# A Mamba stage on one core: the state's C rows fetched by DMA, two PSUM banks for B, the short convolution as matmuls with diagonal weights, last columns kept by GpSimd, dt and u made earlier

## The chip, the cores and the metric

The kernel runs on one core of a Trainium2 chip. The metric is the time on the device in microseconds (us), lower is better. The program is one launch with several stages one after the other: a Mamba layer, two feed-forward layers, attention, and a mixture of experts. The change touches the Mamba stage alone.

## The reference, cut to what matters

There are 4096 tokens of width 256; inside the layer the width is DI = 512, with DS = 16 states for each of the 512 channels. All arithmetic is float32.

```python
xz = einsum('bld,ed->ble', x, in_proj_w)              # 256 -> 1024
xs, z = split(xz, 2)
xs = silu(causal depthwise convolution of 4 taps (xs) + conv_b)
x_dbl = einsum('bld,ed->ble', xs, x_proj_w)           # 512 -> 16 (dt_r) + 16 (B) + 16 (C)
dt = softplus(dt_r @ dt_proj_w.T + dt_proj_b)         # 16 -> 512
dA = exp(dt[..., None] * A); dBx = dt[..., None] * Bm[:, :, None, :] * xs[..., None]
# over the tokens:  h = dA_t * h + dBx_t ;  y = sum over the 16 states of h * C_t
y = (ys + D * xs) * silu(z)
return einsum('bld,ed->ble', y, out_proj_w)           # 512 -> 256
```

## The kernel before, in words

Channels lie on the 128 partitions, in 4 groups called m; tokens lie in the free dimension, in 8 chunks of CH = 512. A chunk has 32 steps k. Step k treats state `k % 16` of two groups m: 0 and 1 in steps 0 to 15, 2 and 3 in steps 16 to 31. For one step:

- TensorE copies row B (and row C) of the state to all partitions: a matmul of `bc3` (B and C, each split into three bf16 parts) with a 0/1 matrix `spread` into the one PSUM bank `B` (and the one bank `C`), lines 505 and 507.
- ScalarE makes dA with two exponentials (line 306, `decay`), copies C from PSUM to `crep` in SBUF (line 327), and keeps the last column of h in `h_end` (line 320, `keep_end`).
- VectorE multiplies u = dt * xs with B into the PSUM tile `dBx` (line 404, 1024 wide), then runs two scans of 512 (line 410), which are the recurrence over the tokens.
- GpSimd multiplies h with C in place (line 217), after `h_end` is kept.
- TensorE adds that product to `Y` in PSUM with the identity as weights (line 520, `add_up`).

`dA`, `h` and `crep` are rings of NR = 4 steps. While chunk i goes through its steps, the preparation of chunk i + 1 is laid between them: `pre(k, ...)` names at which step k each engine does a piece of it, behind `state(k)` and `post(k)`. The pieces are: norm and transposes; projection into two PSUM banks `W` (line 452, two groups m at a time); the convolution on VectorE (lines 366 to 373, at k = 11 and 15); silu; the projection to B, C and dt_r (line 487, k = 20); B and C split on VectorE (lines 383 to 389, k = 22); the dt projection (line 499); softplus through Abs, Exp and Ln on ScalarE, and its last operation, line 395 on VectorE, as the first thing of the next chunk (`begin`), with u made by GpSimd (line 228) right after it. `post` holds the work on a chunk's result: the gate (lines 420 and 426) for the first half of the channels at k = 17, for the second half at k = 1 of the next chunk; the out projection (line 543) at k = 2 and its addition to X (line 438) at k = 4.

Every engine has its own instruction stream in the order of this code; semaphores tie them together. `wait_past(eng, sem, value)` is a wait that is left out where the value is not positive. Chunks 1 to 6 lie in a hardware loop of two chunks a pass.

## Time and profile before

| | |
|---|---|
| median of 3 runs | 5695.57 us (5686.56 to 5702.28) |
| the profiled execution's own time | 5692.58 us |
| its span in the trace | 5690.8 us |
| VectorE (DVE) busy | 4838.8 us, 85% |
| TensorE (PE) busy | 4587.3 us, 81% |
| ScalarE (ACT) busy | 3680.8 us, 65% |
| GpSimd (POOL) busy | 1277.9 us, 22% |

A row of the timeline gives the start and the length of an instruction or a run of equal ones in us, the engine, the line of the kernel, the operation, output and inputs, the number of instructions (x), and in brackets how long the engine sat idle before it and what released it. A float32 matmul stands in the trace as two MATMUL records. Records of an engine can overlap by some hundredths of a microsecond, so the pace is read from start to start.

### The profile page before, as it was taken

To read this page: it belongs to the slowest core of one execution; us is meant where nothing else is said; L and a number is where in the kernel's file an instruction comes from. 1 tells how busy PE (TensorE), PEld (TensorE's weight loads), DVE (VectorE), ACT (ScalarE), POOL (GpSimd) and SP (SyncE) were. 2 spreads that over 40 slices of the span, in tenths; PEclk is the share of its full clock that TensorE was granted. 3 is DMA by queue.
4 is the path that set the end of the run, shared out by engine and by line. 5 is a ranking of instruction groups with operands and counts; after the bars stand their busy time and mean duration, and the time that the engine had idled before them with its cause. 6 is when DMAs were issued, how large, how long until landed. Compare 5 with 4: busy or idle time off the path is not lost. (4 is left out here: it accounts for less than half of the span.)

```text
span 5690.8 us, 85460 instructions
## 1 busy us (share of the span) xinstructions
PE 4587.3 (81%) x21250; PEld 2143.5 (38%) x21250; DVE 4838.8 (85%) x8291; ACT 3680.8 (65%) x8896; POOL 1277.9 (22%) x1594
## 2 busy tenths in 40 slices
PE   5777777776878899989899898989989992369996
PEld 2322333223565333323333333333333320258885
DVE  5888888886655699999999999999999996677777
ACT  4555555553243499989899998999989991123331
POOL 2555454553300111111111111111111113200100
PEclk8888888889989799999999999999999996589998
DMA  1000000000001301101011101011010101000000
GB/s 54 1 0 1 0 0 0 0 0 32 23 6 34 78 1 14 14 13 14 4 14 14 15 12 15 3 15 14 12 15 3 14 3 34 0 17 11 14 8 30
DMA packets 113929, 78.84 MB, mean 14 GB/s; under 512 B 73059, under 2 KB 109414, under 8 KB 109942
## 3 DMA queue, kind: packets, MB, share of 16 engines
q1 hardware_dynamic: 112774, 73.81, 6.6%
q8 instruction: 174, 2.85, 0.2%
q14 instruction: 261, 2.14, 0.1%
q10 hardware_dynamic: 720, 0.05, 0.0%
HBM read 52.86 MB, written 20.97 MB: 13 GB/s over the span
## 5 line engine op out<-in xcount | busy, mean ns | idle before, releaser
L1449 DVE TENSOR_REDUCE a_neg_c<-a_S 128x1 f32<-128x512 f32 x4096 | 2492.3, 681 | 62.1 <-PE a_S L1499 55.0
L1423 ACT ACTIVATE a_S<-a_S,a_neg_c 128x512 f32<-128x512 f32 (+3 forms) x2304 | 1525.8, 667 | 100.5 <-DVE a_neg_c L1449 97.3
L1499 PE MATMUL a_S<-a_k,a_q 96*128 96x512 bf16 x4096 | 1291.0, 394 | 242.3 <-ACT a_S L1423 160.2
L1433 ACT ACTIVATE a_prob<-a_B 128x512 f32<-128x512 f32 (+3 forms) x2304 | 1322.0, 601 | 155.3 <-PE a_B L1513 153.9
L1513 PE MATMUL a_B<-a_q,a_k 99*128 99x512 bf16 (+3 forms) x2304 | 795.1, 367 | 63.3 <-ACT a_prob L1433 42.2
L1499 PEld LDWEIGHTS a_S<-a_k,a_q 96*128 96x128 bf16 x4096 | 344.9, 99 | 1115.9 <-ACT a_S L1423 880.3
L217 POOL TENSOR_TENSOR m_h<-m_h,m_crep 128x1024 f32<-128x1024 f32 x256 | 611.5, 2389 | 603.0 <-ACT m_h_end L320 600.4
L520 PE MATMUL m_Y<-m_h,ident 128*128 128x512 f32 x1024 | 587.3, 703 | 134.4 <-POOL m_h L217 98.5
L410 DVE TENSOR_TENSOR_SCAN m_h<-m_dA,m_h_end,m_dBx 128x512 f32<-128x512 f32 x512 | 627.7, 1268 | 15.1 <-ACT m_dA L306 4.6
L1385 POOL TENSOR_TENSOR a_prob<-a_prob,a_keep 128x128 f32<-128x128 f32 x512 | 228.4, 456 | 1724.6 <-ACT a_prob L1433 1720.3
L1423 ACT ACTIVATION_READ_ACCUMULATOR a_S<-a_S,a_neg_c 128x1 f32 x2304 | 567.3, 246 | 0.0
L1525 PE MATMUL a_zacc<-a_prob,a_vh 128*32 128x512 f32 x3584 | 491.0, 620 | 1.8
L1513 PEld LDWEIGHTS a_B<-a_q,a_k 99*128 99x128 bf16 x2304 | 223.2, 99 | 578.5 <-issue 425.3
L404 DVE TENSOR_TENSOR m_dBx<-m_u,m_B 128x1024 f32<-128x1024 f32 x256 | 314.4, 1228 | 134.1 <-PE m_B L505 87.9
L520 PEld LDWEIGHTS m_Y<-m_h,ident 128*128 128x128 f32 x1024 | 211.1, 218 | 387.0 <-issue 173.8
L306 ACT ACTIVATE m_dA<-m_dt,m_a_neg 128x512 f32<-128x512 f32 x512 | 341.7, 717 | 19.6 <-DVE m_dt L395 19.3
L320 ACT COPY m_h_end<-m_h 128x2 f32<-128x2 f32 x256 | 49.0, 191 | 424.8 <-DVE m_h L410 424.4
L1915 ACT ACTIVATE e_gate<-e_G 128x512 f32<-128x512 f32 x144 | 86.0, 597 | 322.5 <-PE e_U L1956 322.5
L505 PE MATMUL m_B<-m_bc,spread 96*128 96x512 bf16 x256 | 111.0, 434 | 215.0 <-DVE m_dBx L404 214.2
L1941 DVE SCALAR_TENSOR_TENSOR Y<-e_O,combine,Y 128x256 f32<-128x256 f32 x576 | 238.0, 475 | 0.2 <-PE e_O L1967 0.2
L1934 DVE TENSOR_TENSOR e_inter_low<-e_inter,e_inter_high 128x512 fp32r<-128x512 f32 x144 | 103.3, 717 | 107.2 <-ACT e_inter_high L1918 107.2
L327 ACT COPY m_crep<-m_C 128x512 f32<-128x512 f32 x256 | 149.4, 584 | 39.8 <-PE m_C L507 39.5
(305 smaller groups left out, 6376.8 us busy)
## 6 DMA issues: line engine op xcount, KB each, us to landing
parts<-p_parts SPq DMA_DIRECT2D x48, 256.0 KB, 2.5
a_q<-parts SPq DMA_DIRECT2D x96, 128.0 KB, 6.4
a_k<-parts SPq DMA_DIRECT2D x96, 128.0 KB, 7.1
X<-in_L_attn_x SPq DMA_DIRECT2D x4, 1024.0 KB, 17.2
tail_x<-in_x_tiles SPq DMA_DIRECT2D x8, 512.0 KB, 4.0
z<-a_z SPq DMA_DIRECT2D x16, 256.0 KB, 4.5
o_z<-z SPq DMA_DIRECT2D x8, 512.0 KB, 3.9
out<-X SPq DMA_DIRECT2D x8, 512.0 KB, 3.0
```

The source lines that it names most:

```text
L217: nc.gpsimd.tensor_tensor(h[:, slot], h[:, slot], crep[:, slot:slot + 1, :].broadcast_to([P, HALF, CH]), ALU.mult).then_inc(g_ready, 1)
L306: last = nc.scalar.activation(dA[:, k % NR, j, :], dt[:, b, m, :], ACT.Exp, scale=a_neg[:, m, ds_of(k):ds_of(k) + 1])
L404: nc.vector.tensor_tensor(dBx[:], u[:, m0:m0 + HALF], B[:].rearrange("p (o t) -> p o t", o=1) .broadcast_to([P, HALF, CH]), ALU.mult).then ...
L410: last = nc.vector.tensor_tensor_scan(h[:, slot, j, :], dA[:, slot, j, :], dBx[:, j, :], h_end[:, ds_of(k), m:m + 1], ALU.mult, ALU.add)
L520: last = nc.tensor.matmul(Y[:, j, :], ident[:], h[:, k % NR, j, :], start=(ds_of(k) == 0), stop=(ds_of(k) == DS - 1))
L1423: nc.scalar.activation(ps, ps, ACT.Exp, bias=neg_c[:, b, i, c:c + 1], accum_out=sums_c[:, b, i, c:c + 1]).then_inc(low_summed, 1)
L1433: nc.scalar.activation(prob[:, x % RING, 0:w], ring_bank("block", x)[:, 0:w], ACT.Exp).then_inc(prob_ready, 1)
L1449: nc.vector.tensor_reduce(neg_c[:, b, i, c:c + 1], S[S_BANK[x]][:], AX.X, ALU.max, negate=True).then_inc(unit_max, 1)
L1499: nc.tensor.matmul(S[S_BANK[x]][:], q[0:QK_ROWS, b, i * P:(i + 1) * P], k[0:QK_ROWS, b, c * KC:(c + 1) * KC], start=True, stop=True).then_ ...
L1513: nc.tensor.matmul(ring_bank(kind, x)[:, 0:w], k[:, b, kb * P:(kb + 1) * P], q[:, b, g * CH:g * CH + w], start=True, stop=True).then_inc(b ...
L1525: last = nc.tensor.matmul(zacc[col:col + VW, :], vh[:, b, kb, :], prob[:, j % RING, :], start=(kb < TPC * (g + 2)), stop=False)
L1941: last = nc.vector.scalar_tensor_tensor(Y[:, tok(c, t), :], O[b][:, t, :], combine[:, tok(c, t), bass.ds(e, 1)], Y[:, tok(c, t), :], ALU.m ...
```

## The change

1. **C.** TensorE no longer spreads C. ScalarE copies B and C from PSUM to `c_sb` (new, at k = 20); SyncE writes the 16 C rows to a small tensor `c_dram` in memory (k = 24), and for every step fetches one row of 2 KB broadcast to 128 partitions into `crep` (256 KB written a step), as soon as the product of four steps ago is done.
2. **B.** B has two PSUM banks, used in turn. TensorE spreads B for step k + 2 at step k, and adds up the product of step k - 2 instead of k - 1.
3. **dBx** is made by two multiplications of 512 instead of one of 1024, and the scans wait for each half apart.
4. **The convolution** moves from VectorE to TensorE: `taps` holds a 128 x 128 diagonal matrix for each of 4 groups and 4 taps (made once at the start), and 4 float32 matmuls accumulate a group in PSUM. ScalarE reads it with the bias added; one silu over 2048 columns follows at k = 18, next to that of z.
5. **h_end** is kept by GpSimd (an addition of zero over 128 x 2) right before its product.
6. **dt and u.** The last softplus operation on VectorE moves from the next chunk's begin to k = 28; GpSimd makes the first half of u at k = 29, the second at k = 3 of the next chunk.
7. The pieces of the preparation move some steps forward, the addition to X from k = 4 to k = 3, and the split of B and C loses one operation of six. The matrix `spread` is half as large.

```diff
-        B = ctx.enter_context(nc.psum_tensor("m_B", [P, CH], F32))
-        C = ctx.enter_context(nc.psum_tensor("m_C", [P, CH], F32))
+        B = [ctx.enter_context(nc.psum_tensor(f"m_B{b}", [P, CH], F32)) for b in range(2)]
...
+                def pre(k, c, b):
+                    if k == 24:
+                        sp.wait_ge(dtr_ready, c + 1)
+                        sp.dma_start(c_dram[b], c_sb[DS:, b]).then_inc(c_stored, 16)
+
+                def begin(i, b):
+                    sp.wait_ge(c_stored, 16 * (i + 1))
+
+                def state(k, i, b):
+                    wait_past(sp, g_ready, i * STEPS + k - NR + 1)
+                    sp.dma_start(crep[:, k % NR], c_dram[b, ds_of(k)].partition_broadcast(P)
+                                 ).then_inc(crep_ready[k % NR], 16)
...
+                    if k == 3:
+                        product(i, b, 1)
+                    pool.wait_ge(h_ready, (i * STEPS + k + 1) * HALF)
+                    nc.gpsimd.tensor_tensor(h_end[:, ds_of(k), m:m + HALF], h[:, slot, :, CH - 1], zero[:, 0:HALF],
+                                            ALU.add).then_inc(h_kept, 1)
+                    pool.wait_ge(crep_ready[slot], (i * (STEPS // NR) + k // NR + 1) * 16)
...
+                        if k == 25:
+                            act.wait_ge(v_ready, c * ND + ND)
+                            wait_past(act, dt_ready, c)
+                            own.done(nc.scalar.activation(soft[:], dt[:, b], ACT.Abs))
+                    elif k == 26:
                         own.done(nc.scalar.activation(soft[:], soft[:], ACT.Exp, scale=-1.0))
-                    elif k == 28:
                         nc.scalar.activation(soft[:], soft[:], ACT.Ln, bias=1.0).then_inc(soft_ready, 1)
...
-                    nc.vector.tensor_tensor(dBx[:], u[:, m0:m0 + HALF], B[:].rearrange("p (o t) -> p o t", o=1)
-                                            .broadcast_to([P, HALF, CH]), ALU.mult).then_inc(b_used, 1)
-                    dve.wait_ge(b_used, i * STEPS + k + 1)
-                    dve.wait_ge(dA_ready, i * STEPS + k + 1)
+                    for j, m in enumerate(ms_of(k)):
+                        wait_past(dve, h_ready, n - HALF + j + 1)
+                        nc.vector.tensor_tensor(dBx[:, j, :], u[:, m, :], B[k % 2][:], ALU.mult).then_inc(b_used, 1)
                     wait_past(dve, g_summed, i * STEPS + k - NR + 1)
                     for j, m in enumerate(ms_of(k)):
-                        last = nc.vector.tensor_tensor_scan(h[:, slot, j, :], dA[:, slot, j, :], dBx[:, j, :],
-                                                            h_end[:, ds_of(k), m:m + 1], ALU.mult, ALU.add)
-                    last.then_inc(h_ready, 1)
+                        dve.wait_ge(b_used, n + j + 1)
+                        dve.wait_ge(dA_ready, n + j + 1)
+                        nc.vector.tensor_tensor_scan(h[:, slot, j, :], dA[:, slot, j, :], dBx[:, j, :],
+                                                     h_end[:, ds_of(k), m:m + 1], ALU.mult, ALU.add).then_inc(h_ready, 1)
...
-                    elif k == 4 and late is not None:
+                    elif k == 3 and late is not None:
...
+                def convolve(c, m):
+
+                    pe.wait_ge(taps_ready, 1)
+                    pe.wait_ge(raw_ready, c * ND + m + 1)
+                    for q in range(DC):
+                        last = nc.tensor.matmul(W[m % 2][:], taps[:, m, q, :], raw[:, m, q:q + CH],
+                                                start=(q == 0), stop=(q == DC - 1))
+                    last.then_inc(conv_ready, 1)
...
-                    if k + 1 < STEPS:
-                        spread_bc(k + 1, i, b)
-                    if k:
-                        add_up(k - 1, i)
+                    if k + 2 < STEPS:
+                        spread_b(k + 2, i, b)
+                    if k >= 2:
+                        add_up(k - 2, i)
```

TensorE's pieces for the next chunk stand after the change at k = 5 (transposes), 7 (projection of groups 0 and 1), 9 (their convolution), 11 (projection of 2 and 3), 13 (their convolution), 15 and 17 (projection of z), 19 (to B, C, dt_r), 22 and 24 (dt); before at 7, 9, none, 13, none, 16 and 18, 20, 23 and 25.

TensorE in the chunk's first steps before the change, around its first projection piece (`m_Y<-m_h` is `add_up`):

```order
L505 MATMUL m_B<-m_bc,spread 128x512 [waits m_b_used,m_bc_ready]
L507 MATMUL m_C<-m_bc,spread 128x512 [waits m_crep_ready]
L520 MATMUL m_Y<-m_h,ident 128x512 [waits m_g_ready]
L520 MATMUL m_Y<-m_h,ident 128x512
L452 MATMUL m_W<-m_xnT,w_in 128x512 [waits m_xnT_ready]
L452 MATMUL m_W<-m_xnT,w_in 128x512 x3
L505 MATMUL m_B<-m_bc,spread 128x512 [waits m_b_used,m_bc_ready]
L507 MATMUL m_C<-m_bc,spread 128x512 [waits m_crep_ready]
```

TensorE after the change at k = 9 to 11, two groups' convolution and the projection behind it:

```order
L527 MATMUL m_Y<-m_h,ident 128x512
L457 MATMUL m_W<-m_raw,m_taps 128x512 [waits m_raw_ready,m_taps_ready]
L457 MATMUL m_W<-m_raw,m_taps 128x512 x3
L457 MATMUL m_W<-m_raw,m_taps 128x512 [waits m_raw_ready,m_taps_ready]
L457 MATMUL m_W<-m_raw,m_taps 128x512 x3
L513 MATMUL m_B<-m_bc,spread 128x512 [waits m_b_used,m_bc_ready]
L527 MATMUL m_Y<-m_h,ident 128x512 [waits m_g_ready]
L527 MATMUL m_Y<-m_h,ident 128x512
L513 MATMUL m_B<-m_bc,spread 128x512 [waits m_b_used,m_bc_ready]
L527 MATMUL m_Y<-m_h,ident 128x512 [waits m_g_ready]
L448 MATMUL m_W<-m_xnT,w_in 128x512 [waits m_conv_read]
```

Each step lost its C matmul, and eight matmuls of the convolution stand between two steps, with the spread of B for two steps ahead queued behind them.

VectorE, one step before the change (the scan prints as SCALAR_TENSOR_TENSOR):

```order
L404 TENSOR_TENSOR m_dBx<-m_u,m_B 128x1024 [waits m_h_ready,m_b_spread]
L410 SCALAR_TENSOR_TENSOR m_h<-m_dA,m_h_end,m_dBx 128x512 [waits m_g_summed,m_dA_ready,m_b_used]
L410 SCALAR_TENSOR_TENSOR m_h<-m_dA,m_h_end,m_dBx 128x512
```

and after it:

```order
L402 TENSOR_TENSOR m_dBx<-m_u,m_B 128x512 [waits m_h_ready,m_b_spread]
L402 TENSOR_TENSOR m_dBx<-m_u,m_B 128x512 [waits m_h_ready]
L407 SCALAR_TENSOR_TENSOR m_h<-m_dA,m_h_end,m_dBx 128x512 [waits m_dA_ready,m_b_used,m_g_summed]
L407 SCALAR_TENSOR_TENSOR m_h<-m_dA,m_h_end,m_dBx 128x512 [waits m_dA_ready,m_b_used]
```

The wide multiplication became two, and each of the four instructions now waits for one that is not its direct forerunner.

ScalarE around softplus after the change (k = 25 to 28); before, one `decay` (two rows of m_dA) stood between the second and the third activation of m_soft, with the load of a table behind it:

```order
L322 ACTIVATE m_soft<-m_dt 128x2048 [waits m_dt_ready,m_v_ready]
L332 ACTIVATE m_dA<-m_dt,m_a_neg 128x512 [waits m_h_ready,m_s_own]
L332 ACTIVATE m_dA<-m_dt,m_a_neg 128x512
L324 ACTIVATE m_soft<-m_soft 128x2048
L325 ACT_TABLE_LOAD
L325 ACTIVATE m_soft<-m_soft 128x2048 [waits m_s_own]
L332 ACT_TABLE_LOAD
L332 ACTIVATE m_dA<-m_dt,m_a_neg 128x512 [waits m_h_ready]
```

Exp and Ln of softplus now stand back to back, between the dA of step 27 and that of step 28.

## Rows read from the trace of the kernel before

**Rows 1.** Chunk 1: busy us of PE, PEld, DVE, ACT, POOL; PE's clock.

```profile
231.44:395.23 163.79, 121.33 (x280) 49.53 (x280) 142.64 (x137) 90.68 (x162) 83.32 (x39) 0.86 0.00 1
```

**Rows 2.** Timeline: first dBx of chunk 0, of chunk 7, last scans.

```profile
75.65 1.23 DVE L404 TENSOR_TENSOR m_dBx<-m_u,m_B 128x1024 f32<-128x1024 f32 x1 [2.46 <-POOL m_u L228]
...
1214.29 1.23 DVE L404 TENSOR_TENSOR m_dBx<-m_u,m_B 128x1024 f32<-128x1024 f32 x1 [4.55 <-POOL m_u L228]
...
1347.03 2.45 DVE L410 TENSOR_TENSOR_SCAN m_h<-m_dA,m_h_end,m_dBx 128x512 f32<-128x512 f32 x2
```

**Rows 3.** Timeline of VectorE inside chunk 2.

```profile
419.51 1.23 DVE L404 TENSOR_TENSOR m_dBx<-m_u,m_B 128x1024 f32<-128x1024 f32 x1 [4.77 <-PE m_B L505]
...
423.15 1.26 DVE L438 TENSOR_TENSOR X<-m_xn,m_W 128x512 f32 x2
...
428.14 1.23 DVE L404 TENSOR_TENSOR m_dBx<-m_u,m_B 128x1024 f32<-128x1024 f32 x1
429.40 2.45 DVE L410 TENSOR_TENSOR_SCAN m_h<-m_dA,m_h_end,m_dBx 128x512 f32<-128x512 f32 x2
431.96 1.23 DVE L404 TENSOR_TENSOR m_dBx<-m_u,m_B 128x1024 f32<-128x1024 f32 x1
...
451.58 1.38 DVE L366 TENSOR_SCALAR m_W<-m_raw,conv_w 128x512 f32<-128x512 f32 x2
...
455.90 1.41 DVE L373 SCALAR_TENSOR_TENSOR m_xs<-m_raw,conv_w,m_W 128x512 f32<-128x512 f32 x2
457.22 1.22 DVE L404 TENSOR_TENSOR m_dBx<-m_u,m_B 128x1024 f32<-128x1024 f32 x1
```

**Rows 4.** Who waited for whom, VectorE in chunk 2: total, times, longest.

```profile
DVE m_dBx L404 <- PE m_B L505: 12.2, 10, 4.8
```

**Rows 5.** Timeline of VectorE: last softplus operation at two chunk starts.

```profile
388.25 2.27 DVE L395 SCALAR_TENSOR_TENSOR m_dt<-m_dt,m_soft 128x2048 f32<-128x2048 f32 x1
395.23 1.23 DVE L404 TENSOR_TENSOR m_dBx<-m_u,m_B 128x1024 f32<-128x1024 f32 x1 [4.71 <-POOL m_u L228]
...
552.75 4.25 DVE L395 SCALAR_TENSOR_TENSOR m_dt<-m_dt,m_soft 128x2048 f32<-128x2048 f32 x1 [0.61 <-issue]
```

**Rows 6.** Timeline of GpSimd beside the first of them.

```profile
388.70 4.02 POOL L217 TENSOR_TENSOR m_h<-m_h,m_crep 128x1024 f32<-128x1024 f32 x1 [1.47 <-ACT m_h_end L320]
```

**Rows 7.** Timeline of TensorE inside chunk 2.

```profile
405.55 3.78 PE L520 MATMUL m_Y<-m_h,ident 128*128 128x512 f32 x4 [4.21 <-DVE m_xs L426]
...
412.19 7.07 PE L543 MATMUL m_W<-w_out,m_xs 128*128 128x256 f32 x32
...
447.96 1.88 PE L520 MATMUL m_Y<-m_h,ident 128*128 128x512 f32 x4
449.68 0.38 PE L505 MATMUL m_B<-m_bc,spread 96*128 96x512 bf16 x1
449.90 0.38 PE L507 MATMUL m_C<-m_bc,spread 96*128 96x512 bf16 x1
...
465.53 3.60 PE L452 MATMUL m_W<-m_xnT,w_in 128*128 128x512 f32 x8
```

**Rows 8.** Busy time by stretch of 5 us; the third number from the end is TensorE's granted clock.

```profile
405.00:410.00 5.00, 4.45 (x7) 1.79 (x8) 4.83 (x13) 0.00 (x0) 2.27 (x5) 0.50 0.00 0
```

**Rows 9.** Groups by line in the Mamba stage: busy us, mean ns | idle before.

```profile
L217 POOL TENSOR_TENSOR m_h<-m_h,m_crep 128x1024 f32<-128x1024 f32 x256 | 611.5, 2389 | 603.0 <-ACT m_h_end L320 600.4 <-ACT m_crep L327 2.5
L306 ACT ACTIVATE m_dA<-m_dt,m_a_neg 128x512 f32<-128x512 f32 x512 | 341.7, 717 | 19.6 <-DVE m_dt L395 19.3
...
L300 ACT ACTIVATE m_soft<-m_soft 128x2048 f32<-128x2048 f32 x8 | 15.3, 1910 | 0.1
...
L300 ACT ACT_TABLE_LOAD x8 | 10.3, 1283 | 0.1
```

**Rows 10.** DMA issues: destination and source, count, KB each, median us to landing.

```profile
parts<-p_parts SPq DMA_DIRECT2D x48, 256.0 KB, 2.5
...
X<-in_L_attn_x SPq DMA_DIRECT2D x4, 1024.0 KB, 17.2
```

More of the change, by code:

```diff
@@ L116, in mamba @@
         a_neg = sb("m_a_neg", [P, ND, DS])
-        spread = sb("spread", [SPLIT * BC, BC, P], BF16)
+        spread = sb("spread", [SPLIT * BC, DS, P], BF16)
+        taps = sb("m_taps", [P, ND, DC, P])
         stats = sb("m_stats", [P, TPC, 6])
@@ L210, in pre, with product @@
                         own.close(LN)
-                def state(k, i, b):
-                    slot = k % NR
-                    pool.wait_ge(crep_ready, i * STEPS + k + 1)
+                    elif k == 29:
+                        product(c, b, 0)
+                def product(c, b, part):
+                    pool.wait_ge(dt_ready, c + 1)
+                    pool.wait_ge(xs_ready, c + 1)
+                    wait_past(pool, b_used, ((c - 1) * STEPS + (part + 1) * DS) * HALF if not isinstance(c, int) or c else 0)
+                    cols = slice(HALF * part, HALF * (part + 1))
+                    nc.gpsimd.tensor_tensor(u[:, cols], dt[:, b, cols], xs[:, b, cols], ALU.mult).then_inc(u_ready, 1)
+                def state(k, i, b):
+                    slot, m = k % NR, ms_of(k)[0]
+                    if k == 3:
[4 more added lines that the diff above has]
+                    pool.wait_ge(crep_ready[slot], (i * (STEPS // NR) + k // NR + 1) * 16)
                     pool.wait_ge(h_kept, i * STEPS + k + 1)
@@ L219, in state @@
                                             ALU.mult).then_inc(g_ready, 1)
[L221 to L231 removed]
+                mamba_chunks(pool, nothing, state, pre, nothing)
             @block.scalar
@@ L354, in pre @@
                         dve.wait_ge(conv_loaded, 16 * 5)
+                        dve.wait_ge(w_first, 16 * 2)
+                        for m in range(ND):
+                            for q in range(DC):
+                                last = nc.vector.tensor_scalar(taps[:, m, q, :], ident[:], conv_w[:, m, q:q + 1], None,
+                                                               ALU.mult)
+                        last.then_inc(taps_ready, 1)
                     elif k == 16 and isinstance(c, int) and c == 0:
@@ L440, in post @@
                         last.then_inc(out_added, 1)
-                mamba_chunks(dve, nothing, state, pre, post, begin)
+                mamba_chunks(dve, nothing, state, pre, post)
                 dve.wait_ge(out_added, NCH)
```

168 lines of the change are left out of this document (68 added, 100 removed).

## The prediction

> **What bounds the kernel now.** The stage is read first by stretches. From the first dBx of chunk 1 to that of chunk 2 pass 163.8 us, of which VectorE works 142.6, TensorE 121.3, ScalarE 90.7 and GpSimd 83.3 [rows 1]. VectorE sets the pace, and idles some 21 us. Chunk 0 takes 155.8 us (231.44 - 75.65), chunk 7 up to its last scan 135 [rows 1, 2]. Everything outside the Mamba stage stays.
>
> The timeline shows how a chunk's time is made. A plain step is 3.82 us from one dBx to the next (431.96 - 428.14): 1.23 for the product, 2.45 for two scans, and 0.14 of gaps, because each waits for the one just ahead of it [rows 3]. 32 steps make 122. Between them stand the convolution, 5.64 us for two groups (457.22 - 451.58), 11.3 a chunk [rows 3], and the other pieces. The waits: 12.2 us for B in chunk 2, 4.8 of it one wait behind the out projection [rows 3, 4], and 4.7 for u after the softplus operation at a chunk's start [rows 5].
>
> **What each part does to VectorE**, per chunk of the middle six:
>
> - Convolution leaves VectorE: -11.3. The split of B and C loses one of six operations of 512 columns, about as long as those of line 366 (1.38 for two): -0.7 [rows 3].
> - u is made ahead: -4.7 [rows 5]. The softplus operation still costs 2.27. GpSimd has room: a product takes 2.4 a step [rows 9], and the h_end operation before it handles 2 columns where the product handles 1024: between 0 and another 2.4, I take 0.3, so 2.7 against a step of 3.6. Then u comes 7.5 us after the dBx of step 29 (two scans 2.45, 0.3, two operations of 2.36), wanted 9.5 after it. Without this cover the 4.7 return.
> - dBx in two halves: the bounds are the row of line 438, two such products of 512 columns in 1.26 [rows 3], and nothing gained. Each instruction now waits for the one before last, which is done, so the 0.14 of gaps goes; an instruction that doesn't wait for its forerunner even starts a little before its end (the last of the convolution ends at 455.90 + 1.41 = 457.31, the next dBx starts at 457.22) [rows 3], as I expect at both edges now, 0.08 each. I take 1.26 + 2.45 - 0.16 = 3.56 a step, so -0.26 x 32 = -8.3. If each edge still costs its gap it is 3.85, a gain of 0.
> - Two B banks: spread two steps ahead, B is never waited for in a plain step: -12.2 [rows 4]; what TensorE's own queue gives back comes next.
>
> Sum: 163.8 - 11.3 - 0.7 - 4.7 - 8.3 - 12.2 = 126.6 before new waits.
>
> **TensorE** at full clock: two matmuls of line 520 take 1.72 (449.68 - 447.96), B 0.22, C 0.22 [rows 7]. A step falls from 2.16 to 1.93. A group pair's projection is 4 float32 matmuls, 3.43 by the same pace (3.60 as recorded) [rows 7]; its convolution is 8, so 6.9. In a chunk that is -7 for C and +13.7 for the convolution: some 104 us of 142, so not the bound as a whole. But it comes bunched: from k = 9 to 17 stand 6.9 + 3.4 + 6.9 + 3.4 + 3.4 = 24 us beside nine steps of 1.93, 41 in all, against 9 x 3.56 = 32 of VectorE. The slack is what two steps of lead hide. I step through it with T(k), the end of dBx(k), T(9) = 0. TensorE: state 9 to 2.1, convolution to 9.0, B(12) just in time (wanted 9.5), add_up(8) to 10.9 (scan 12 wants it at 10.7), B(13) and add_up(9) to 12.8, projection to 16.2, two steps to 20.1, second convolution to 27.0. Scan 16 was to start at 25.4; its dBx needs B(16) from 27.2, then add_up(12) is done at 29.1 and dA(16), behind ScalarE's read of the last convolution, at 28.6. VectorE loses 3.7 there, and 0.7 before. The gate behind scan 17 waits for add_up(15), which stands behind the projection of z: 3.3 more.
>
> - Addition to X at k = 3. Between T(1) and T(2) lie two scans (2.4), the gate (2.6, from two operations like line 366's and one like a dBx), norm statistics (1.8, my estimate from four operations of 256 columns) and a dBx, 7.9 in all, and TensorE works 1.9 of it: at T(2) it has been idle for 6. A like gap of 4.2 is followed by four records in 3.78 instead of 1.9, at a granted clock of 0.50, the 1.2 GHz level [rows 7, 8]. So state 2 ends at 3.9, the out projection (7.07) at 11.1 [rows 7], and VectorE, ready at 5.9, waits 5.3. Before it waited 4.8 for B at the same place: this one is moved, not gone.
> - ScalarE loses the C copy and h_end and has room as a whole, but Exp and Ln of softplus stand back to back before dA(28): 1.91 + 1.28 + 1.91 + 1.28 + 0.67 = 7.1 [rows 9], starting 5 us before scan 28 wants it (the dt projection, Abs and dA(27) come first): 1.8. At k = 20 silu costs 0.2.
>
> New waits: 5.3 + 0.7 + 3.7 + 3.3 + 0.2 + 1.8 = 15.0, so 141.6; stepping through the whole chunk gives 142.5, which I take. A middle chunk gains 21.3, six of them 128. Chunk 0 has neither the old wait of 4.8 nor the new of 5.3: 21.3 - 4.8 + 5.3 = 22. Chunk 7 has no preparation: 8.3 + 4.8 - 5.3 = 8.
>
> - The start: one silu over all groups after the z projection, and the copy of B and C, lie ahead of the first step: a table of 1.28 and a silu as long as Ln's 1.91 [rows 9] no longer under the z projection, a copy more (0.6, half of 1.2 for 1024 columns), an operation of 0.7 less: +3. The taps are made on VectorE while it waits for the first projection: 0.
>
> **C by DMA.** 256 KB a step. Slot k is free when product k - 4 ends and wanted when product k starts: 4 x 3.56 - 2.4 = 11.8 us. The nearest row moves 256 KB in 2.5 us, the farthest is 1024 KB in 17.2 [rows 10]. I take the first, since size is equal: hidden, 0. SyncE has no other work here; its store of C at k = 24 waits for nothing late.
>
> A row where GpSimd and VectorE meet: beside the softplus operation of 2.27, a product took 4.02 instead of about 2.4 [rows 5, 6, 9], and where the product was first, the softplus operation took 4.25 [rows 5]. At k = 28 it starts at the end of a scan, ahead of the product: 0 for VectorE, the 1.6 fall on GpSimd. The Trainium skill (SBUF — State Buffer, Who interferes with whom) says that a VectorE instruction with two SBUF inputs and a GpSimd instruction that reads SBUF exclude each other and that the first one issued wins. By that rule a late GpSimd would cost up to 2.0 a chunk, 16 us in all; the trace agrees with both orders.
>
> **Sum.** Against the profiled execution's own time: 5692.6 - 128 - 22 - 8 + 3 = 5537.6. The median shown (5695.57) lies 3 above the profiled execution's own time (5692.58, around a span of 5690.8), so I say 5541.
>
> **The rivals.**
>
> - *Few new waits* (7 in 100). If ScalarE and TensorE run further ahead than I step them, most of the 15 goes, at most 11 a chunk: 5541 - 8 x 11 = 5453, so 5450 to 5480. Against it: the 41 against 32 does not depend on order.
> - *TensorE slower* (6 in 100). Where VectorE splits B and C, and at the gate, TensorE sits idle some 5 us, and the clock falls as in [rows 8]: five microseconds at 1.2 GHz cost it 2.5. If the clock falls inside the bunch as well, two or three times, and the steps stay at 3.82, the stage gains 20 to 70 only: 5630 to 5678. Against it: inside the bunch TensorE never pauses.
> - *No change* (4 in 100): all of the gain returned, to within 0.3%, which is about what a measurement here can tell. A fetch of C of about 18 us would do it, as the next rival shows.
> - *Slower* (7 in 100): the fetch of C. 128 copies of one row of 2 KB stand in no row of the trace. Four slots are in flight; once landing L exceeds 11.8, a step costs (L + 2.4) / 4, one landing and one product a slot. Before, a step cost 163.8 / 32 = 5.12 with all that stands between, so from L = 18.1 on the kernel is slower; at L = 20 a step is 5.6, a chunk 179, and 8 x 15.4 = 123 give about 5815. For it: X at 17.2 [rows 10], though at four times the size and behind other loads. Against it: the row of the same size.
> - The forecast: 76 in 100.
>
> **The numbers.** The forecast's low end takes half of the new waits away (8 x 7.5 = 60), its high end the whole gain of the step's pace (8 x 8.3 = 66) and a fall of the clock a chunk (8 x 2.5 = 20): 5480 to 5630. The bounds of the fetch of C, 2.5 to 17.2 us, reach from here to no change, and all above 11.8 is left to the last two rivals. With the edges of the two neighbouring cases this holds 8 in 10. Faster by over 0.3%: 76 + 7 + 6 = 89; same 4; slower 7.
>
> **What would show it.** Right: dBx to dBx at 3.5 to 3.6 in plain steps; no wait of VectorE for GpSimd's u; addition to X waiting about 5 us for the out projection; waits for TensorE's sum or B near k = 16 and at the gate; crep landing in 2 to 4 us and no wait for it; middle chunks of about 142. Wrong: GpSimd idle until a DMA; a plain step still at 3.8; TensorE's granted clock well under 0.86 over a chunk.

## The result and the profile after

The changed kernel takes 5549.32 us (median of 4 runs, 5547.01 to 5551.86) against 5696.66 for the kernel before: a ratio of 0.974 [0.973, 0.976]. The forecast was 5541 us in a range of 5480 to 5630. The total agrees; below it two of its terms don't, and what was forecast as one stage's gain came from two places.

The page of the changed kernel: busy time and share of the span by engine; then its largest DMA group (KB each, median us to landing).

```profile
span 5548.5 us, 86198 instructions
PE 4558.4 (82%) x21250; PEld 2166.3 (39%) x21250; DVE 4717.8 (85%) x8427; ACT 3513.6 (63%) x8386; POOL 1328.3 (24%) x1850
...
m_crep<-c_states SPq DMA_DIRECT2D x256, 256.0 KB, 3.1
```

Chunks 1 and 2 by stretch, from first dBx to first dBx, columns as in [rows 1].

```profile
220.96:364.74 143.78, 116.41 (x280) 51.67 (x280) 127.85 (x152) 69.33 (x98) 89.49 (x71) 0.92 0.20 59
364.74:509.22 144.48, 114.67 (x280) 50.96 (x280) 127.93 (x152) 70.22 (x100) 90.35 (x72) 0.93 0.21 59
```

Chunk 1 was 163.8 us and is 143.8: VectorE's work fell by 15, its idle time from 21 to 16. TensorE's clock rose from 0.86 to 0.92.

Timeline of VectorE: the first dBx of chunk 0; then chunk 1, with every wait over 0.4 us in order and a plain step between the first two of them; the last scans of the stage.

```profile
83.13 1.29 DVE L402 TENSOR_TENSOR m_dBx<-m_u,m_B 128x512 f32<-128x512 f32 x2 [2.46 <-POOL m_u L238]
...
245.32 1.28 DVE L434 TENSOR_TENSOR X<-m_xn,m_W 128x512 f32 x2 [5.84 <-PE m_W L551]
...
257.16 1.27 DVE L402 TENSOR_TENSOR m_dBx<-m_u,m_B 128x512 f32<-128x512 f32 x2
258.33 2.45 DVE L407 TENSOR_TENSOR_SCAN m_h<-m_dA,m_h_end,m_dBx 128x512 f32<-128x512 f32 x2
260.69 1.27 DVE L402 TENSOR_TENSOR m_dBx<-m_u,m_B 128x512 f32<-128x512 f32 x2
...
293.17 1.29 DVE L402 TENSOR_TENSOR m_dBx<-m_u,m_B 128x512 f32<-128x512 f32 x2 [2.97 <-PE m_B L513]
294.95 2.45 DVE L407 TENSOR_TENSOR_SCAN m_h<-m_dA,m_h_end,m_dBx 128x512 f32<-128x512 f32 x2 [0.48 <-ACT m_dA L332]
...
304.04 1.41 DVE L416 SCALAR_TENSOR_TENSOR m_Y<-m_xs,skip_d,m_Y 128x512 f32<-128x512 f32 x2 [3.10 <-PE m_Y L527]
...
349.56 2.45 DVE L407 TENSOR_TENSOR_SCAN m_h<-m_dA,m_h_end,m_dBx 128x512 f32<-128x512 f32 x2 [2.21 <-ACT m_dA L332]
...
1215.74 2.44 DVE L407 TENSOR_TENSOR_SCAN m_h<-m_dA,m_h_end,m_dBx 128x512 f32<-128x512 f32 x2
```

Who waited for whom, VectorE in chunk 1 (total, times, longest):

```profile
DVE X L434 <- PE m_W L551: 5.8, 1, 5.8
DVE m_h L407 <- ACT m_dA L332: 3.4, 4, 2.2
DVE m_dBx L402 <- PE m_B L513: 3.2, 2, 3.0
DVE m_Y L416 <- PE m_Y L527: 3.1, 1, 3.1
```

A plain step went from 3.82 [rows 3] to 3.53 us (260.69 - 257.16), and the convolution and the wait for u are gone from VectorE. The waits come to 15.5 us in place of the 16.9 of [rows 4, 5], and are other ones: the addition to X (before it B waited there, 4.77 in [rows 3]), B(16), the gate, dA(28). The last scans end at 1218.2 instead of 1349.5 [rows 2]: 131 us of the 142 by which the span shrank. The other 11 lie where no code changed (below).

Over the whole stage VectorE waited about as long after the change as before, 120 against 123 us. Before, 87.9 were for B and 28.9 for u; now 40.0 stand at the addition to X, 26.5 at the gate, 25.9 before scans for dA, and 23.3 for B. What the stage gained is VectorE's own work and its gaps.

The sizes used below are "the stage": from the start of the first scan to that of the last. It is 1270.1 us before (76.91 to 1347.03) and 1131.4 after (84.33 to 1215.74). The expectations count it to some 1.5 us more (1133 for 1131.4); only differences are used. Each stage figure comes from one traced execution of its kernel.

### The profile page after: what moved, and what is told of

It is laid out like the page before. It is cut to its first block and busy times, and to the rows that moved or that the text cites. A ratio compares the mean times of both kernels' runs of the same rounds, so it can differ in the third digit from the quotient of the medians.

```text
span 5548.5 us, 86198 instructions
## 1 busy us (share of the span) xinstructions
PE 4558.4 (82%) x21250; PEld 2166.3 (39%) x21250; DVE 4717.8 (85%) x8427; ACT 3513.6 (63%) x8386; POOL 1328.3 (24%) x1850
## 5 line engine op out<-in xcount | busy, mean ns | idle before, releaser
L1507 PEld LDWEIGHTS a_S<-a_k,a_q 96*128 96x128 bf16 x4096 | 345.4, 99 | 1121.0 <-ACT a_S L1431 878.2
L407 DVE TENSOR_TENSOR_SCAN m_h<-m_dA,m_h_end,m_dBx 128x512 f32<-128x512 f32 x512 | 626.5, 1266 | 29.8 <-ACT m_dA L332 25.9
L527 PE MATMUL m_Y<-m_h,ident 128*128 128x512 f32 x1024 | 536.4, 652 | 4.3 <-POOL m_h L250 4.3
L332 ACT ACTIVATE m_dA<-m_dt,m_a_neg 128x512 f32<-128x512 f32 x512 | 330.2, 712 | 156.8 <-DVE m_h L407 151.6
L402 DVE TENSOR_TENSOR m_dBx<-m_u,m_B 128x512 f32<-128x512 f32 x512 | 325.7, 683 | 27.7 <-PE m_B L513 23.3
L513 PEld LDWEIGHTS m_B<-m_bc,spread 96*128 96x128 bf16 x256 | 25.0, 98 | 405.6 <-DVE m_dBx L402 252.0
L1938 DVE TENSOR_TENSOR e_inter<-e_gate,e_U 128x512 f32<-128x512 f32 x144 | 99.2, 689 | 77.2 <-ACT e_gate L1923 73.7
```

Source lines behind the costliest of these rows:

```text
L332: nc.scalar.activation(dA[:, k % NR, j, :], dt[:, b, m, :], ACT.Exp, scale=a_neg[:, m, ds_of(k):ds_of(k) + 1]).then_inc(dA_ready, 1)
L402: nc.vector.tensor_tensor(dBx[:, j, :], u[:, m, :], B[k % 2][:], ALU.mult).then_inc(b_used, 1)
L407: nc.vector.tensor_tensor_scan(h[:, slot, j, :], dA[:, slot, j, :], dBx[:, j, :], h_end[:, ds_of(k), m:m + 1], ALU.mult, ALU.add).then_inc ...
L527: last = nc.tensor.matmul(Y[:, j, :], ident[:], h[:, k % NR, j, :], start=(ds_of(k) == 0), stop=(ds_of(k) == DS - 1))
L1507: nc.tensor.matmul(S[S_BANK[x]][:], q[0:QK_ROWS, b, i * P:(i + 1) * P], k[0:QK_ROWS, b, c * KC:(c + 1) * KC], start=True, stop=True).then_ ...
```

## The experiments

Each is one edit of the changed kernel unless it says otherwise. The kernel before ran beside them each time, at 5698 to 5701 us; the changed kernel did not, so its 5549.32 and its trace stand for it throughout.

### 1. The addition to X one step later

```diff
-                    elif k == 3 and late is not None:
+                    elif k == 4 and late is not None:
```

> The changed kernel with one edit: the addition to X is back at k = 4 instead of k = 3. Theory A (the wait is VectorE standing in front of the out projection, and step 4 can be done meanwhile, because B(4) is already spread when the out projection begins): the wait of VectorE before the addition falls from 5.7 us to about 2, a chunk gets 3.6 us shorter in chunks 1 to 7, the whole about 25 us shorter than the changed kernel: 5524. Rival B (the wait moves once more, to B for step 5, which TensorE spreads only after the out projection, or to the transposes of the next chunk, which wait for the addition): no change, 5549.

5522.39 us (5519.77 to 5524.67), ratio 0.969 [0.967, 0.970]; stage 1107.7, 23.7 less than the changed kernel's. Who waited for whom, VectorE over its stage:

```profile
DVE X L434 <- PE m_W L551: 13.5, 7, 2.7
```

In the changed kernel that row is 40.0, 7 times, up to 6.2. Theory A, then: the new wait was real time on VectorE, set by the place of one operation; before the change it stood at step 4. This is the fastest kernel of the study.

### 2. Ln apart from Exp

```diff
                     elif k == 26:
                         own.done(nc.scalar.activation(soft[:], soft[:], ACT.Exp, scale=-1.0))
+                    elif k == 27:
                         nc.scalar.activation(soft[:], soft[:], ACT.Ln, bias=1.0).then_inc(soft_ready, 1)
```

> The changed kernel with one edit: Ln of softplus moves from k = 26 to k = 27, so that ScalarE makes dA(28) between Exp and Ln. Theory A: the wait of the scan of step 28 for dA (2.2 us in chunks 1 to 6, 4.0 in chunk 0) goes, and dA(29) is ready in time: 6 x 2.2 + 4.0 = 17 us less, 5532. Rival B: the same 5.1 us of table loads and Ln now stand before dA(29), and the wait shows up at scan 29 with nearly the same length: 5549.

5548.9 us (5543.18 to 5553.28), ratio 0.974 [0.972, 0.975]; stage 1131.7, nothing gained. The waits for dA did fall, from 25.9 us in the stage to 8.7, but the gain went at once. Timelines of VectorE and GpSimd beside the softplus operation:

```profile
489.53 3.87 DVE L393 SCALAR_TENSOR_TENSOR m_dt<-m_dt,m_soft 128x2048 f32<-128x2048 f32 x1 [1.03 <-ACT m_soft L326]
```

```profile
488.91 2.34 POOL L250 TENSOR_TENSOR m_h<-m_h,m_crep 128x1024 f32<-128x1024 f32 x1
```

VectorE now waits 1.0 us for Ln, and so its operation starts behind GpSimd's product instead of ahead of it, and lasts 3.87 instead of 2.27. 2.2 us of wait became 1.0 of wait and 1.6 of a longer operation (median of the eight: 3.88). The scans' waits for a sum also grew, from 2.3 to 7.1 us in the stage, while those at the gate fell by 4.7. The time is rival B's, but not its mechanism: scan 29 did not take the wait over.

### 3. The convolution back on VectorE

```diff
+                    elif k in (9, 13):
+                        pair = (0, 1) if k == 9 else (2, 3)
...
-                    elif k in (9, 13):
-                        for m in (0, 1) if k == 9 else (2, 3):
-                            convolve(c, m)
```

> The changed kernel with the convolution back on VectorE (16 operations of 512 columns a chunk, at k = 9 and 13, result in PSUM, read by ScalarE as in the changed kernel); everything else as changed. Theory A (TensorE's bunch is what the waits near k = 10, 16 and at the gate come from): VectorE gets 11.3 us a chunk more work but loses about 7.5 us of waits, so seven chunks cost 7 x 3.8 = 27 us: 5576. Rival B (the waits come from ScalarE's order or from the lag of the sum, not from the convolution's matmuls, and stay): 7 x 11.3 = 79 us: 5628.

5590.6 us (5589.06 to 5596.04), ratio 0.981 [0.980, 0.983]; stage 1152.1, 20.7 more. The 7 x 11.3 = 79 us that VectorE takes back in the stage (chunk 0 is prepared before it) are mostly paid by waits that vanish: those for B (23.3 in the stage, none left), at the gate (26.5 to 6.7), for dA (25.9 to 14.9). So the taps on TensorE were worth 21 us net in the stage, not 79, near the 27 of theory A. The total rose by 41: another 17 came behind the stage, from the first matmul of the attention stage on, where no line differs, and their cause stays open.

### 4. dBx as one instruction

```diff
-                    for j, m in enumerate(ms_of(k)):
-                        wait_past(dve, h_ready, n - HALF + j + 1)
-                        nc.vector.tensor_tensor(dBx[:, j, :], u[:, m, :], B[k % 2][:], ALU.mult).then_inc(b_used, 1)
+                    wait_past(dve, h_ready, n)
+                    nc.vector.tensor_tensor(dBx[:], u[:, ms_of(k)[0]:ms_of(k)[0] + HALF],
+                                            B[k % 2][:].rearrange("p (o t) -> p o t", o=1)
+                                            .broadcast_to([P, HALF, CH]), ALU.mult).then_inc(b_used, HALF)
```

> The changed kernel with dBx again as one multiplication of 1024 columns that waits for both scans of the step before; two B banks stay. Theory A (the pace of 3.54 instead of 3.82 us comes from the halves, which wait for the instruction before last): plain steps go back to 3.82; where TensorE sets the pace (about 9 steps of a chunk with preparation) nothing changes: 7 x 23 x 0.28 + 32 x 0.28 = 54 us more, 5603. Rival B (the gaps went because B is spread earlier): plain steps stay near 3.55 and the time at 5549.

5599.64 us (5586.91 to 5604.56), ratio 0.982 [0.980, 0.984]; stage 1178.9, 47.5 more. Timeline of VectorE, a plain step:

```profile
1156.54 1.23 DVE L401 TENSOR_TENSOR m_dBx<-m_u,m_B 128x1024 f32<-128x1024 f32 x1
1157.86 2.45 DVE L408 TENSOR_TENSOR_SCAN m_h<-m_dA,m_h_end,m_dBx 128x512 f32<-128x512 f32 x2
1160.44 1.23 DVE L401 TENSOR_TENSOR m_dBx<-m_u,m_B 128x1024 f32<-128x1024 f32 x1
```

The total came as theory A forecast, but the step did not: it is 3.85 us in the first steps of chunk 0 and 3.90 to 3.91 nearly everywhere else, not the 3.82 of the kernel before, with 0.09 us and more before the scans where that kernel has 0.03 [rows 3]. So this edit takes away some 0.37 a step and not 0.29, and 47.5 us is more than the old form would cost. Why its gap is wider was not followed. The edit changes the width and the waits at once; that the gain comes from neither half waiting for the instruction right before it is argued from the overlaps in the rows (last section), not shown by itself.

### 5. B spread one step ahead

```diff
-                    wait_past(pe, b_used, (c * STEPS + k - 1) * HALF)
+                    wait_past(pe, b_used, (c * STEPS + k) * HALF)
...
-                    if k + 2 < STEPS:
-                        spread_b(k + 2, i, b)
+                    if k + 1 < STEPS:
+                        spread_b(k + 1, i, b)
```

(and one B instead of two ahead of a chunk). B of the next step now waits until this step's dBx has read its own, so the second bank holds nothing of use.

> Both banks of B stay, but B of a step is spread only one step ahead, as before the change, instead of two. Theory A (the two banks gain by the lead, since B then lies ahead of the bunches of TensorE): VectorE waits for B again behind the convolution's matmuls (k = 9 to 14), behind the projections and at step 16, 12 us or more in a chunk where the changed kernel shows 3.2, so 8 x 9 = 72 us at the least and up to 150: 5620 to 5700 us. Theory B (the lead is not needed, the old wait for B was one of the single bank's own turnaround): waits for B stay under 4 us in a chunk and the time within 15 us of 5549.

5553.12 us (5549.99 to 5555.36), ratio 0.974 [0.972, 0.976]; stage 1121.0, which is 10.4 *less* than with two banks in use. VectorE in chunk 1:

```profile
DVE m_dBx L402 <- PE m_B L513: 7.6, 3, 3.6
DVE X L434 <- PE m_W L550: 5.1, 1, 5.1
DVE m_h L407 <- ACT m_dA L332: 1.5, 2, 1.3
DVE m_Y L416 <- PE m_Y L526: 1.3, 1, 1.3
```

B is waited for longer, as theory A says (7.6 against 3.2), but not by 9 a chunk, and the gate and dA less (1.3 and 1.5 against 3.1 and 3.4). The waits sum to 15.5 in both. Theory A's price is refuted, and theory B's bound of 4 us is passed too: the lead does remove waits for B, and as much comes back elsewhere. Nor are the 10.4 us spread over the chunks. Four of the six middle chunks are as long with either lead, within 0.7 us. Chunks 3 and 5, where a pass of the loop begins, take 146.7 and 150.0 us in the changed kernel and 143.6 here (from softplus operation to softplus operation), which is 9.5 of the 10.4. The total did not show the 10 us, because the part behind the stage took 14 more (last section).

### 6. C by TensorE and ScalarE again

On top of experiment 5. The row spread here is B's instead of C's, so the product is not with C, and C's fetches by DMA still run, into a tile that nothing reads; B has one bank, C the other.

```diff
+                    wait_past(pe, c_copied, c * STEPS + k)
+                    nc.tensor.matmul(B[1][:], spread[:, ds_of(k), :], bc3[:, b], start=True, stop=True
+                                     ).then_inc(c_spread, 1)
...
+                    act.wait_ge(c_spread, i * STEPS + k + 1)
+                    wait_past(act, g_ready, i * STEPS + k - NR + 1)
+                    nc.scalar.copy(crep[:, k % NR, :], B[1][:]).then_inc(c_copied, 1)
```

> Built on the kernel with B one step ahead (5553 us, 7.6 us of waits for B in chunk 1): TensorE again spreads a second row per step into the other bank, behind B, and ScalarE copies it to SBUF for GpSimd's product, as before the change. Left out: the row spread is B's instead of C's, so the product is with B; C's fetches by DMA still run, into a tile that nothing reads. Theory A (the waits for B that the change removed came from C's matmul and ScalarE's copy in the same order of work, not from the single bank): VectorE waits 12 us or more for B in a chunk, and 5 to 9 us per chunk come back in all: 5595 to 5625 us. Theory B (TensorE and ScalarE have room for it): B's waits stay at 7 to 8 us in chunk 1 and the time within 15 us of 5553.

5601.06 us (5596.72 to 5603.07), ratio 0.982 [0.981, 0.984], 48 more than experiment 5; stage 1176.5, 55.5 more. VectorE in chunk 1:

```profile
DVE m_dBx L408 <- PE m_B L519: 11.1, 7, 4.0
```

The same row over the stage, here, in the kernel before, in experiment 5 and in the changed kernel:

```profile
DVE m_dBx L408 <- PE m_B L519: 88.0, 53, 4.0
```

```profile
DVE m_dBx L404 <- PE m_B L505: 87.9, 69, 6.1
```

```profile
DVE m_dBx L402 <- PE m_B L513: 55.5, 23, 3.6
```

```profile
DVE m_dBx L402 <- PE m_B L513: 23.3, 14, 3.3
```

Theory A for the time. For the waits for B it is half of the story: of the 65 us that the change removed, 32 come back with the lead (experiment 5) and 32.5 with C. The two halves are not worth the same. What the lead saved was paid elsewhere, while C on TensorE and ScalarE costs 55.5 us of the stage: 32.5 at B, 12.9 before scans for dA, 6.2 at the addition to X, and small ones.

### 7. Both: addition at step 4, B one ahead

> The addition to X at step 4 and B spread one step ahead together. From the first scan to the last the Mamba stage took 1133 us in the changed kernel, 1109 with the addition at step 4, and 9 to 10 less than the changed kernel with B one ahead. Theory A (the two are independent): 1099 to 1101 us from the first scan to the last, and 5512 us (5505 to 5520, the attention stage varies by that much). Theory B (both shorten the same waits, those for sums that stand late in TensorE's queue): the stage stays at 1107 to 1110 us, and the time at 5522.

5542.41 us (5537.65 to 5547.21), ratio 0.972 [0.971, 0.974]; stage 1121.5. Neither theory: 13.8 us *more* than the addition at step 4 alone. VectorE in chunk 1:

```profile
242.76 1.29 DVE L402 TENSOR_TENSOR m_dBx<-m_u,m_B 128x512 f32<-128x512 f32 x2 [6.07 <-PE m_B L513]
```

The out projection stands in TensorE's queue ahead of B(4). With two steps of lead B(4) lies ready, and the addition alone has to clear the projection; with one step the dBx of step 4 waits for it, 6.07 us, whatever is done with the addition. So the second bank costs 10 us with the addition at step 3 and gains 14 with it at step 4. The two were edits of one wait.

### 8. The gate at step 18 too

On top of experiment 1: `k == 17` becomes `k == 18` for the first gate.

> The addition to X at step 4 instead of 3 (as in the run before it) and the first gate behind step 18 instead of 17. Theory A (the gate waits only because it stands right behind the matmuls that add up step 15): its 3.1 us per chunk go, and the time is 5522 - 8 x 2.5 to 3.1 = 5497 to 5502 us. Theory B (TensorE's first addition of step 16 now waits for the gate, and what is queued behind it on TensorE, B and the projections, comes late): the gate's wait goes but comes back at B or at the second half's sums, and the time stays at 5522, within 8.

5531.05 us (5517.73 to 5535.61), ratio 0.970 [0.968, 0.971]; stage 1107.5 against 1107.7: theory B in its size (the total is 9 us more, the stage is not). The wait at the gate goes (26.2 us in the stage to 4.3), and comes back as one for dA, 27.7 to 48.5, not at B as theory B had it: in chunk 1, VectorE waits one scan later.

```profile
314.19 2.45 DVE L407 TENSOR_TENSOR_SCAN m_h<-m_dA,m_h_end,m_dBx 128x512 f32<-128x512 f32 x2 [3.20 <-ACT m_dA L332]
```

In front of that dA ScalarE has two tables of 1.28 us and the two silu operations of 1.91 and 1.89 (307.05 to 313.36), behind its reads of the z projection; the gate had only stood in front of that wait.

### 9. u behind the chunk's start again

```diff
-                    elif k == 29:
-                        product(c, b, 0)
...
+                def begin(i, b):
+                    product(i, b, 0)
```

> The first half of u is made again at the head of its chunk, behind the last product with C, instead of behind step 29; everything else as changed. Theory A (making u ahead was worth what the prediction took, 4.7 us at each chunk's head): VectorE waits 4.7 to 5.0 us for u at the head of chunks 1 to 7, less the 0.9 that it waits at the head of every second chunk now: 7 x 4.9 - 3 x 0.9 = 31, so 5580 us (5572 to 5590). Theory B (GpSimd has room enough by then, or VectorE makes the wait up at the next stall): the time stays within 10 us of 5549.

5602.51 us (5600.56 to 5614.33), ratio 0.983 [0.982, 0.985], 53 more; stage 1186.5, 55.1 more, where theory A said 31. Its own term was right, at the head of a chunk:

```profile
227.48 1.29 DVE L403 TENSOR_TENSOR m_dBx<-m_u,m_B 128x512 f32<-128x512 f32 x2 [5.29 <-POOL m_u L236]
```

That is 36.8 us over chunks 1 to 7. Then the stalls move with it: dA 37.9 instead of 25.9, the scans' wait for a sum 8.2 instead of 2.3, the addition to X 42.9 instead of 40.0. Together 57.6, less 2.5 at the gate and the 1.8 of the loop's turn, which the wait for u covers. That leaves 53 of the 55.1. Why these three grow was not followed.

### 10. The softplus operation and u a step later

On top of experiment 7: Ln at k = 27, VectorE's softplus operation at 29, GpSimd's half of u at 30.

> As the run before, and Ln at step 27, VectorE's softplus operation at step 29 instead of 28, GpSimd's first half of u at step 30 instead of 29. Theory A (softplus apart gained nothing because VectorE's operation then waited for Ln and met GpSimd's product; a step later it does neither): the softplus operation takes 2.27 us again without a wait, the wait for dA(28) goes from 1.3 to 0, and the stage loses 8 to 12 us against the run before: 5502 us. Theory B (GpSimd's product then runs into the end of the chunk and u or the sums are late): VectorE waits 1 to 2 us for u or a sum at each chunk's head, and the time stays within 5 us of the run before.

5546.22 us (5540.9 to 5550.17), ratio 0.973 [0.971, 0.974]; stage 1125.1, 3.6 more than experiment 7: theory B in time. Theory A's first half holds as well, since the softplus operation takes 2.27 us without a wait. The wait for dA is gone (11.7 us in the stage to 2.0), and u is late by 1.8 at each head:

```profile
361.81 1.29 DVE L403 TENSOR_TENSOR m_dBx<-m_u,m_B 128x512 f32<-128x512 f32 x2 [1.77 <-POOL m_u L238]
```

### 11 and 12. Two slots for C and wider fetches

Two slots for C instead of four, and four rows (then five) in a fetch, of which the product reads one. In the kernel with five rows the product reads other rows of C than it should.

```diff
-                    wait_past(sp, g_ready, i * STEPS + k - NR + 1)
-                    sp.dma_start(crep[:, k % NR], c_dram[b, ds_of(k)].partition_broadcast(P)
+                    wait_past(sp, g_ready, i * STEPS + k - 2 + 1)
+                    r = ds_of(k) // 4 * 4
+                    sp.dma_start(crep[:, k % 2], c_dram[b, r:r + 4].partition_broadcast(P)
```

> C comes into two slots instead of four, and each fetch brings four rows of C (1024 KB) instead of one (256 KB), of which the product reads the one that it needs. The fetch of a step starts when the product two steps before it has ended. With L from issue to landing, two steps then take no less than L + 0.4 (a semaphore and the end of the wait) + 2.4 (the product). Theory A (C is hidden only while its fetch lands within the slack, and beyond it sets the pace): L comes out above 2 x 3.54 - 2.8 = 4.3 us, and the step becomes (L + 2.8) / 2; with L of 6 to 12 us a step of 4.4 to 7.4, so 256 steps x 0.9 to 3.9 = 230 to 990 us more, 5780 to 6540 us. Theory B (the fetch is spread over 16 engines and costs little more for four rows, L under 4.3): the pace stays at 3.54 and the time within 20 us of 5549.

> As the run with two slots and four rows, with five rows in a fetch (1280 KB). Four rows took 4.6 us from issue to landing, one row 3.1, so five some 5.1. Theory A (from L = 4.3 on the fetch sets the pace, at (L + 2.8) / 2 for a step): L of 5.1 makes a step of 3.95, so 256 x 0.4 = 105 us more: 5650 us (5600 to 5700), and GpSimd waits for C at nearly every step. Theory B (GpSimd catches up in VectorE's stalls, and the four slots of h take up the lag): under 30 us more, 5549 to 5580.

Four rows: 5558.33 us (5547.11 to 5562.68), ratio 0.974 [0.973, 0.976], stage 1134.6. Five rows: 5571.54 us (5556.8 to 5579.77), ratio 0.978 [0.976, 0.979], stage 1130.8. The DMA group with four rows, that with five, and with five GpSimd's waits over the stage and VectorE behind its last scan:

```profile
m_crep<-c_states SPq DMA_DIRECT2D x256, 1024.0 KB, 4.6
```

```profile
m_crep<-c_states SPq DMA_DIRECT2D x256, 1280.0 KB, 6.0
```

```profile
POOL m_h L251 <- DMA m_crep<-c_states: 313.4, 203, 3.7
```

```profile
1231.37 1.41 DVE L417 SCALAR_TENSOR_TENSOR m_Y<-m_xs,skip_d,m_Y 128x512 f32<-128x512 f32 x2 [15.17 <-PE m_Y L528]
```

With five rows the fetch lands in 6.0 us, and GpSimd waits for it 203 times. Its pace comes near what the formula of theory A gives: five products in a row in chunk 7 start at 1162.02, 1165.59, 1170.27, 1173.83 and 1178.79, 4.2 us a step against (6.0 + 2.8) / 2 = 4.4. Yet VectorE isn't slowed over the stage: theory B. Its plain step is 3.53, but its mean step, with all that stands between, is 1131 / 256 = 4.4, and four slots of h carry the lag from one to the next. The lag is seen where no stall is left to absorb it: near the end of chunk 7 a scan waits 2.3 us for a sum, and behind the last scan VectorE waits 15.2 us for the last one, where the changed kernel waits 4.8. The four executions with five rows lie 23 us apart and the traced one is the fastest, so the total says little here.

Four rows tell the same: at 4.6 us the fetch is above the 4.3 of theory A, whose formula gives 3.7 a step, some 40 us more than at 3.54. The stage took 3 us more, and GpSimd waited for C only 43 times, 29.3 us in all.

## Why the prediction held, and where not

Its own execution took 5550.15 us, 12.6 more than the 5537.6 of the sum. In the Mamba stage 155 us were forecast and 131 came; 11 came from outside. The total is thus nearer than its parts: the 24 us missing in the stage and the 11 that nobody forecast partly cancel, and that is luck.

- **What bounds, and the plain step**: right. VectorE sets the pace, 3.53 measured for 3.56. Experiment 4 gives 47.5 us of the stage net against the term's 66 gross; its wide step of 3.91 is slower than the old 3.82, so the term's net worth against the old form is less, and stays open.
- **The middle chunks**: 18.6 us gained in each (982.9 to 871.2 for six, from the heads of chunks 1 and 7) against 21.3. The new waits were stepped out well for a chunk (15.5 measured for 15.0: 5.84 for 5.3 at the addition, 3.45 for 3.7 at step 16, 3.10 for 3.3 at the gate, 2.21 for 1.8 at dA(28)). But the scan at dA(28) waits 4.04 in chunks 0 and 5, and chunks 3 and 5, where a loop pass begins, take 146.7 and 150.0 us instead of some 143.5: one stepped chunk showed neither, and they are 10 of the 16 us missing here. Timeline of VectorE: the softplus operation of step 28 in chunks 2 to 5, and the scan of 4.04.

```profile
495.39 2.27 DVE L392 SCALAR_TENSOR_TENSOR m_dt<-m_dt,m_soft 128x2048 f32<-128x2048 f32 x1
...
642.06 2.27 DVE L392 SCALAR_TENSOR_TENSOR m_dt<-m_dt,m_soft 128x2048 f32<-128x2048 f32 x1
...
785.52 2.27 DVE L392 SCALAR_TENSOR_TENSOR m_dt<-m_dt,m_soft 128x2048 f32<-128x2048 f32 x1
...
933.15 2.45 DVE L407 TENSOR_TENSOR_SCAN m_h<-m_dA,m_h_end,m_dBx 128x512 f32<-128x512 f32 x2 [4.04 <-ACT m_dA L332]
935.51 2.27 DVE L392 SCALAR_TENSOR_TENSOR m_dt<-m_dt,m_soft 128x2048 f32<-128x2048 f32 x1
```

- **Two B banks, -12.2** is the step that failed, in its cause. In chunk 1 the waits for B were 12.2 us before, 11.1 with C on TensorE and ScalarE and one step of lead (experiment 6), 7.6 without C there (5), and 3.2 as changed. So half of what went is the lead's and half is C's. The lead's half won no time as the kernel stands, where the lead costs 10 us (experiment 5), and it takes the addition at step 4 to make it pay (7). Taking C off both engines is worth 55.5 us of the stage, and the prediction counted that only as 7 us of TensorE's work in a chunk. The sum came out near because the term and its returns were counted together; that is luck, not mechanism. The last 1.1 us of the 12.2 no run accounts for.
- **Convolution, -11.3** a chunk: right on VectorE, and the bunch of 41 us against 32 that it makes on TensorE was the right reading; net it is worth 20.7 us for the stage (experiment 3), not 7 x 11.3 = 79.
- **u ahead, -4.7**: its direct size was near (5.3 a head); the whole is 55 for the kernel (experiment 9), more than the term.
- **The addition to X, "moved, not gone"**: right, and shown: 5.84 us here; a step later 24 us of the stage come off (experiment 1).
- **Where GpSimd and VectorE meet**: "0 for VectorE" was right, though not the operation that pays. Timeline of VectorE, then of GpSimd, at the end of chunk 2:

```profile
495.39 2.27 DVE L392 SCALAR_TENSOR_TENSOR m_dt<-m_dt,m_soft 128x2048 f32<-128x2048 f32 x1
...
509.22 1.29 DVE L402 TENSOR_TENSOR m_dBx<-m_u,m_B 128x512 f32<-128x512 f32 x2 [0.94 <-DVE m_h L407]
```

```profile
495.55 2.15 POOL L246 TENSOR_TENSOR m_h_end<-m_h,m_zero 128x2 f32<-128x2 f32 x1 [3.06 <-DVE m_h L407]
497.85 2.35 POOL L250 TENSOR_TENSOR m_h<-m_h,m_crep 128x1024 f32<-128x1024 f32 x1
...
503.93 2.37 POOL L238 TENSOR_TENSOR m_u<-m_dt,m_xs 128x1024 f32<-128x1024 f32 x1
506.25 0.20 POOL L246 TENSOR_TENSOR m_h_end<-m_h,m_zero 128x2 f32<-128x2 f32 x1
```

  An operation on 2 columns takes 2.15 instead of 0.20 us and ends with VectorE's operation (497.7). u is still ready at 506.3, two microseconds before the last scans end (508.3). The 0.94 us at 509.22 is not GpSimd's: it stands only at the heads of chunks 3 and 5, where the loop turns, before the change too (0.61, named issue, in [rows 5]) and in experiment 2 without the long h_end (1.02, named issue). The rule of the Trainium skill (SBUF — State Buffer, Who interferes with whom) that the prediction weighed, the first one issued wins, agrees with these rows and with experiment 2 in the other order (3.87).
- **Start and chunk 0**: +7.5 for +3, and 18.0 gained for 22. TensorE idles 3.9 us for the one silu over all groups, and its next matmuls run at the slower pace (granted clock 0.60 from 50 to 55 us):

```profile
52.51 6.30 PE L495 MATMUL m_W<-m_xs,w_xp 128*112 128x512 f32 x8 [3.90 <-ACT m_xs L306]
```

  The same eight records took 3.60 before the change: 2.7 of the 4.5 that were missed. In chunk 0 the 4.04 for dA(28) stands against 1.8. Chunk 7, to its last scan, gained 9 for 8.
- **C by DMA, hidden**: right, 3.1 us for 2.5 assumed, no wait for it. The slower rival's threshold (L = 18.1) was worked out from the mean step, and experiments 11 and 12 speak for that form: their formula took the plain step and was wrong by that. No run had a fetch above what the mean step hides, so the threshold itself stays untested.
- **"Everything outside the Mamba stage stays"**: not measured so. The next section has it.

Undone one at a time, the parts come to 55.5 (C) + 20.7 (convolution) + 47.5 (dBx) + 55.1 (u) - 23.7 (addition at 3) - 10.4 (second bank) = 144.7 us of the stage, which is near the 138.7 between the two kernels. This is not a proof that nothing is missing: the parts share waits, experiment 4's form is slower than the old one, and three parts were never undone. These are the last column kept by GpSimd instead of ScalarE, the sum taken two steps behind instead of one, and the earlier places of the pieces. Before the change GpSimd's products waited 600 us in all for ScalarE's h_end [rows 9]. Most of that is VectorE's own pace, but the first of the three may have a share in the gain; no run tells.

## What to carry to other kernels

When work is moved to another engine, write down that engine's queue in the order of issue, and ask who stands behind each bunch: here the edits of one step to Ln, the gate, the lead of B and u mostly shifted a wait of 1 to 6 us from one operation to the next. What gained clearly was work and gaps taken off the pacing engine, C taken off the two engines that feed it, and, once, a reader placed one step further behind its bunch (24 us). A lead and the place of the reader have to be set together: the second bank lost 10 us with the addition at step 3 and gained 14 with it at step 4. Whether a slower transfer shows is read from the mean step of its reader, with all its stalls, not from the plain one, as long as there are slots enough to carry the lag between two stalls. Waits for one thing that vanish are no measure of a gain: here half of those for B went without any time won.
